# Sharing element-wise work between VectorE and GpSimd, and spreading softmax sums with float16 products, in a two-layer decoder kernel

### Which function is being tuned?

```python
# layer 0, per sequence
x = x + attention(norm(x))            # 16 heads of 32, causal softmax, projections Wq Wk Wv Wo
x = x + grouped_attention(norm(x), context)   # 32 query heads of 16, 8 key/value heads, no projections
x = x + mx_ffn(norm(x))               # weights and activations quantised in blocks of 32
#   _quantize_mx: scale = 2**(floor(log2(max|block|)) - emax), elements rounded to a tiny float
# layer 1, per sequence
B, C, delta_bias = split(norm(x) @ Wx)
delta = softplus(delta_bias[..., :, None] + B[..., None, :])     # 32 heads x 128 states
h_t = exp(delta_t * A) * h_(t-1) + delta_t * delta_t             # scan over 256 rows
y = einsum('blhn,bln->blh', hs, C)                               # the product with C
x = x + ((y[..., None] + xg * Dp) * sigmoid(x @ Wg)) @ Wo
x = x + cross_attention(norm(x), context)                        # 16 heads of 32
x = x + lora_experts(norm(x))
```

### What was edited?

Five things are done together. The reciprocals are written as a float16 part for the high and one for the low half of the 128 rows (two further VectorE operations), and are spread by one 128x128 float16 product in place of four float32 products; the sums carry a factor of 2^-12 to keep them in range. In the quantiser, the multiplication by the inverse scale and the addition of the rounding constant are split in halves of 1024 columns, one on VectorE and one on GpSimd. In the scan sublayer one of four heads is multiplied by C on GpSimd. The low parts of all but one of layer 1's weights are made on GpSimd. The strings of the order are new on every engine, and there are 63 and 85 filler groups in place of 73 and 106. Small changes of buffer sizes, which keep the layout, are left out here.

```diff
+SUMS = 2.0 ** -12
...
+        spread = sb(top, "spread", [P, 2 * DC, P], F16)
+        low_rows = sb(top, "low_rows", [P, 4])
...
-            own(nc.gpsimd.memset(ones_of_four[:, 0, :], 1.0))
+            own(nc.gpsimd.memset(ones_of_four[:, 0, :], SUMS))
...
             for i in range(1, 2 * DC):
-                own(nc.gpsimd.memset(ones_of_four[:, i, i:i + 1], 1.0))
+                own(nc.gpsimd.memset(ones_of_four[:, i, i:i + 2 * DC + 1:2 * DC], SUMS))
...
+            own(nc.gpsimd.memset(spread[:], 0.0))
+            own(nc.gpsimd.memset(low_rows[:], 1.0))
+            for first, keep in ((0, -2 * DC), (2 * DC, 4 * DC - 1)):
+                own.wait()
+                own(nc.gpsimd.affine_select(out=spread[:].rearrange("p a (j d) -> p a j d", j=4),
+                                            in_=spread[:].rearrange("p a (j d) -> p a j d", j=4),
+                                            compare_op=ALU.not_equal, fill=SUMS, base=-first,
+                                            pattern=[[-1, 2 * DC], [-32, 4], [0, 32]], channel_multiplier=1))
+                own(nc.gpsimd.affine_select(out=low_rows[:], in_=low_rows[:], compare_op=ALU.is_ge, fill=0.0, base=keep,
+                                            pattern=[[32 if first else -32, 4]], channel_multiplier=-1 if first else 1))
+            for width in (2, 1):
+                own.wait()
+                own(nc.gpsimd.tensor_tensor(low_rows[:, 0:width], low_rows[:, 0:width], low_rows[:, width:2 * width], ALU.add))
...
+            def pool(self, pool, i):
+                yield
+                w = self.items[i][0]
+                pool.wait_ge(self.high_ready, self.first + i + 1)
+                if i:
+                    pool.wait_ge(self.low_ready, self.first + i)
+                nc.gpsimd.tensor_tensor(w.low, self.staged(i), w.high, ALU.subtract).then_inc(self.low_ready, 1)
+
             def dve(self, dve, i):
                 yield
                 w = self.items[i][0]
                 dve.wait_ge(self.high_ready, self.first + i + 1)
+                if i:
+                    dve.wait_ge(self.low_ready, self.first + i)
                 rows = slice(P - w.low.shape[0], P)
...
+                self.low_part, self.halves = (self.rc[:, P:S].bitcast(F16)[:, P * i:P * i + P] for i in range(2))
...
+                    if n == 0 and half == 0:
+                        pe.wait_ge(done_pool, 30)
...
                     for i in range(2 * TT):
-                        for j in range(4):
-                            at = 32 * j + 2 * TT * half + i
-                            last = nc.tensor.matmul(bank[b][32 * j:32 * j + 32, i * P:(i + 1) * P],
-                                                    ident[:, at:at + 1].broadcast_to([P, HD1]), self.rc[:, 0:P],
-                                                    start=True, stop=True)
+                        last = nc.tensor.matmul(bank[b][:, i * P:(i + 1) * P], spread[:, 2 * TT * half + i, :],
+                                                self.halves, start=True, stop=True)
...
-                nc.vector.reciprocal(self.rc[:, 0:P], bank[self.b[2]][:, 0:P]).then_inc(self.r_ready, 1)
+                if n == 0:
+                    dve.wait_ge(done_pool, 30)
+                own(nc.vector.reciprocal(self.rc[:, 0:P], bank[self.b[2]][:, 0:P]))
+                own.wait()
+                own(nc.vector.tensor_scalar(self.low_part, self.rc[:, 0:P], low_rows[:, 0:1], None, ALU.mult))
+                own.wait()
+                nc.vector.tensor_tensor(self.halves, self.rc[:, 0:P], self.low_part, ALU.subtract
+                                        ).then_inc(self.r_ready, 1)
...
-                mark = own(nc.vector.tensor_scalar(q_inv.bitcast(I16), q_e.bitcast(I16)[:, 0::2], -1.0, float(254 << 7),
-                                                   ALU.mult, ALU.add))
+                nc.vector.tensor_scalar(q_inv.bitcast(I16), q_e.bitcast(I16)[:, 0::2], -1.0, float(254 << 7),
+                                        ALU.mult, ALU.add).then_inc(self.factor_ready, 1)
+                yield
+                dve.wait_ge(self.factor_ready, 2 * i + 1)
+                mark = own(nc.vector.tensor_tensor(blocks(y[:, 0:1024]), blocks(y[:, 0:1024]),
+                                                   broadcast(q_inv[:, 0:1024 // BLOCK], 2, BLOCK), ALU.mult))
                 yield
                 own.wait(mark)
-                mark = own(nc.vector.tensor_tensor(blocks(y), blocks(y), broadcast(q_inv, 2, BLOCK), ALU.mult))
+                dve.wait_ge(self.half_done, 2 * i + 1)
+                mark = own(nc.vector.tensor_scalar(c.bitcast(I32), y.bitcast(I32), EXPONENT, None, ALU.bitwise_and))
                 yield
                 own.wait(mark)
-                mark = own(nc.vector.tensor_scalar(c.bitcast(I32), y.bitcast(I32), EXPONENT, None, ALU.bitwise_and))
-                yield
-                own.wait(mark)
-                mark = own(nc.vector.tensor_scalar(c, c, 0.25, ALIGN / 2, ALU.max, ALU.mult))
-                yield
-                own.wait(mark)
-                mark = own(nc.vector.tensor_tensor(y, y, c, ALU.add))
+                nc.vector.tensor_scalar(c, c, 0.25, ALIGN / 2, ALU.max, ALU.mult).then_inc(self.factor_ready, 1)
+                yield
+                dve.wait_ge(self.factor_ready, 2 * i + 2)
+                mark = own(nc.vector.tensor_tensor(y[:, 0:1024], y[:, 0:1024], c[:, 0:1024], ALU.add))
                 yield
                 n = (1024 if self.units[i][1] == "down" else D) // BLOCK
                 own.wait(mark)
+                dve.wait_ge(self.half_done, 2 * i + 2)
                 if i:
                     dve.wait_ge(self.w_ps, 2 * i)
...
+            def pool(self, pool, i):
+                y, c = self.raw[i % 2][:, 1024:2048], self.c[:, 1024:2048]
+                blocks = y.rearrange("p (n b) -> p n b", b=BLOCK)
+                yield
+                pool.wait_ge(self.factor_ready, 2 * i + 1)
+                nc.gpsimd.tensor_tensor(blocks, blocks, broadcast(self.q_inv[:, 1024 // BLOCK:2048 // BLOCK], 2, BLOCK), ALU.mult
+                                        ).then_inc(self.half_done, 1)
+                yield
+                pool.wait_ge(self.factor_ready, 2 * i + 2)
+                nc.gpsimd.tensor_tensor(y, y, c, ALU.add).then_inc(self.half_done, 1)
...
                     pe.wait_ge(s["hc_ready"], G + 1)
+                    pe.wait_ge(self.half_done, self.halves_before + G + 1)
                     for i in range(HG):
...
                 if n >= 2:
-                    act.wait_ge(s["hc_ready"], NG * (n - 1))
+                    act.wait_ge(s["y_mm"], NG * (n - 1))
...
-                    nc.vector.tensor_tensor(heads, heads, broadcast(self.cs[n % 2][:, :], 1, HG), ALU.mult
+                    nc.vector.tensor_tensor(heads[:, 0:3, :], heads[:, 0:3, :], broadcast(self.cs[n % 2][:, :], 1, 3), ALU.mult
                                             ).then_inc(s["hc_ready"], 1)
+
+            def pool_scan(self, pool, n):
+                s = self.s
+                for g in range(NG):
+                    G = NG * n + g
+                    heads = self.hs[:, G % 2, 3:HG, :]
+                    yield
+                    pool.wait_ge(s["hs_ready"], G + 1)
+                    if g == 0:
+                        pool.wait_ge(s["cs_ready"], n + 1)
+                    nc.gpsimd.tensor_tensor(heads, heads, broadcast(self.cs[n % 2][:, :], 1, 1), ALU.mult
+                                            ).then_inc(self.half_done, 1)
...
-                pe.wait_ge(done_pool, 21)
+                pe.wait_ge(done_pool, 22)
...
-                             in_turn(lambda i: keep_clock(pe, banks, 5, i), 73),
-                             in_turn(lambda i: keep_clock(pe, banks, 2, i), 106))
+                             in_turn(lambda i: keep_clock(pe, banks, 5, i), 63),
+                             in_turn(lambda i: keep_clock(pe, banks, 2, i), 85))
...
-                             in_turn(lambda i: weights_a.dve(dve, i), items_a),
-                             in_turn(lambda i: weights_f.dve(dve, i), items_f))
+                             in_turn(lambda i: weights_a.dve(dve, 3), 1))
...
-                             in_turn(lambda n: lora.norm.pool(pool, own, n)))
+                             in_turn(lambda n: lora.norm.pool(pool, own, n)),
+                             in_turn(lambda i: quantised.pool(pool, i), units),
+                             in_turn(lambda i: weights_a.pool(pool, i + i // 3), items_a - 1),
+                             in_turn(lambda i: weights_f.pool(pool, i), items_f),
+                             in_turn(lambda n: ssm.pool_scan(pool, n)))
...
```

More of the change, by code:

```diff
@@ L88 @@
-    "pool": (
[L89 to L93, removed]
+        "jjjjjjjjjjjjjjjjjjjjjjjjjjjjaajjaaaaaaaaaacaaaaaaaaaaaaaaaaaaaaaacajjjaaajcaaaaacaaaajaaaaajjaaj"
@@ new lines @@
+        "jajjaacjjaaaaaaaacjaajjaaaaaaaaaacaaaaaaabaaaaaaaabaabaabaaacbajjjabakbakakabajaaabacakaaababaja"
```

(77 more changed lines are left out.)

61 lines of the change are left out of this document (3 added, 58 removed).

### What does the profiler show before the change?

The page is one execution under the profiler, slowest core; times in us unless marked ns, Lnnn a source line. Parts: engine busy times, 40 slices in busy tenths (PEclk is TensorE's granted clock), DMA queues, the critical chain, the costliest instruction groups (busy, mean ns, idle before and its releaser), DMA issues.

```text
span 1508.7 us, 33847 instructions
## 1 busy us (share of the span) xinstructions
PE 1382.4 (92%) x13525; PEld 787.1 (52%) x13590; DVE 1285.9 (85%) x1961; ACT 1039.2 (69%) x1888; POOL 448.8 (30%) x519
## 2 busy tenths in 40 slices
PE   6888988999999999999989788999999998989998
PEld 5554545464464554554453444556555555555564
DVE  7999999989699888878797899978789888969753
ACT  3445375574865847675786779996899798979531
POOL 3433052323431513312432340242341314131510
PEclk9899999999999999999999989999999999999999
DMA  6313122201102002002220003202020210202020
GB/s 225 111 57 99 39 69 71 78 16 43 37 15 71 23 29 50 16 9 71 95 65 30 15 2 123 62 7 47 19 57 21 55 51 25 61 2 47 15 57 29
DMA packets 52956, 76.04 MB, mean 50 GB/s; under 512 B 7744, under 2 KB 22592, under 8 KB 52288
## 3 DMA queue, kind: packets, MB, share of 16 engines
q1 hardware_dynamic: 52800, 73.87, 17.2%
HBM read 38.98 MB, written 9.44 MB: 32 GB/s over the span
## 4 chain that ended last, share of the span: by engine, by line
PE 48%; DVE 32%; ACT 9%; issue 6%; POOL 3%; DMA 1%; ACTq 0%; DVEq 0%; POOLq 0%
PE bank L202 17%; PE bank L1200 5%; DVE mix_NM L1089 5%; DVE ssm_HS L1559 3%; PE bank L543 3%; PE bank L1002 2%; PE bank L551 2%; PE bank L1226 2%; PE bank L987 2%; PE bank L531 2%; PE bank L566 2%; DVE ssm_HS L1565 2%; PE bank L504 2%; PE bank L962 1%; DVE attn_NM L692 1%
## 5 line engine op out<-in xcount | busy, mean ns | idle before, releaser
L1062 ACT ACTIVATE mix_P<-bank 128x512 f32<-128x512 f32 x256 | 142.4, 604 | 44.4 <-PE bank L987 43.8
L1089 DVE TENSOR_REDUCE mix_NM<-bank 128x2 f32<-128x512 f32 x256 | 162.7, 681 | 7.5 <-PE bank L962 6.9
L1318 POOL TENSOR_TENSOR ffn_room<-ffn_room 128x512 f32<-128x512 f32 x64 | 91.4, 1429 | 242.3 <-ACT ffn_room L1257 176.9
L742 POOL TENSOR_SCALAR_AFFINE_SELECT cross_P<-cross_P 128x256 f32<-128x256 f32 x128 | 90.7, 718 | 232.6 <-ACT cross_P L651 232.4
L1559 DVE TENSOR_TENSOR_SCAN ssm_HS<-ssm_DA,ssm_DD 128x1024 f32<-128x1024 f32 x64 | 150.8, 2357 | 4.8 <-PE bank L1424 2.6
L742 POOL TENSOR_SCALAR_AFFINE_SELECT attn_P<-attn_P 128x256 f32<-128x256 f32 x128 | 81.8, 652 | 200.7 <-ACT attn_P L651 200.6
L1507 ACT ACTIVATE ssm_DA<-ssm_Z,A_T 128x255 f32<-128x255 f32 x256 | 111.6, 499 | 1.4 <-DVE ssm_HS L1559 1.0
L1957 PE MATMUL bank<-ident 128*128 128x256 bf16 x712 | 103.4, 284 | 0.5 <-DVE XR L724 0.5
L651 ACT ACTIVATE attn_P<-bank 128x384 f32<-128x384 f32 x128 | 64.0, 500 | 44.3 <-PE bank L532 43.1
L651 ACT ACTIVATE cross_P<-bank 128x384 f32<-128x384 f32 x128 | 62.4, 488 | 39.0 <-PE bank L532 38.1
L1565 DVE TENSOR_TENSOR ssm_HS<-ssm_HS,ssm_CS 128x1024 f32<-128x1024 f32 x64 | 81.5, 1273 | 1.0
(11 more groups left out here) (403 smaller groups left out, 4026.4 us busy)
## 6 DMA issues: line engine op xcount, KB each, us to landing
attn_stack<-attn_P SPq DMA_DIRECT2D x96, 128.0 KB, 2.5
cross_stack<-cross_P SPq DMA_DIRECT2D x96, 128.0 KB, 2.4
ffn_room<-f_gate SPq DMA_DIRECT2D x4, 1024.0 KB, 5.3
XR<-x SPq DMA_DIRECT2D x8, 512.0 KB, 7.1
ffn_room<-f_up SPq DMA_DIRECT2D x4, 1024.0 KB, 5.4
ffn_room<-f_down SPq DMA_DIRECT2D x4, 1024.0 KB, 5.4
x_mid<-XR SPq DMA_DIRECT2D x8, 512.0 KB, 3.0
XR<-x_mid SPq DMA_DIRECT2D x8, 512.0 KB, 3.8
```

The lines of the kernel that those rows point to most:

```text
L742: nc.gpsimd.affine_select(out=diagonal, in_=diagonal, compare_op=ALU.is_ge, fill=0.0, base=0, pattern=[[0, 2], [1, P]], channel_multiplier ...
L1062: nc.scalar.activation(self.p[h % 8], bank[b4[h % 2]][:, :], ACT.Exp, scale=HD2 ** -0.5).then_inc(s["p_ready"], 1)
L1089: nc.vector.tensor_reduce(self.nm[:, t, 16 * i + 2 * g:16 * i + 2 * g + 2], bank[b4[u % 3]][:, :].rearrange("p (c k) -> p c k", c=2), AX.X ...
L1318: nc.gpsimd.tensor_tensor(self.inter[q % 2][:, 512 * (g % 2):512 * (g % 2) + 512], self.sg[g % 2], self.up[g % 2], ALU.mult).then_inc(s["i ...
```

### What were the times without the change?

| | |
|---|---|
| median of 3 runs | 1509.86 us (1506.73 to 1512.02) |
| the profiled execution: its own time, its span | 1510.44 us, 1508.7 us |
| busy over the span | TensorE 1382.4 (92%), VectorE 1285.9 (85%), ScalarE 1039.2 (69%), GpSimd 448.8 (30%) |
| 0 to 300 us, quantising and first attentions | TensorE 257.3, VectorE 279.8, ScalarE 148.0, GpSimd 98.7 |
| 300 to 850 us, rest of layer 0 | TensorE 519.0, VectorE 466.2, ScalarE 379.8, GpSimd 172.9 |
| 850 to 1400 us, layer 1 | TensorE 508.0, VectorE 479.7, ScalarE 475.0, GpSimd 154.2 |
| 1400 to 1508 us, the end | TensorE 98.1, VectorE 60.2, ScalarE 36.4, GpSimd 23.0 |
| the chain of waits, by engine | TensorE 48%, VectorE 32%, ScalarE 9%, issue 6%, GpSimd 3%, DMA 1% |
| of it, the spreading of the reciprocals (L566) | 2% |
| weight load of TensorE | 787.1 us (52%), beside the products |

### Did it help?

The edit hardly moved the run time (-0.37%).

The changed kernel takes 1504.04 us (median of 20 runs, 1501.37 to 1508.77), the kernel before 1509.39 us in 20 runs beside it. The ratio is 0.9963, with a 95% interval from 0.9954 to 0.9972: faster, but by 5.4 us where 24 to 26 us were forecast. The execution that was profiled took 1507.57 us, the third longest of the 20 and 3.5 us above their median.

The account below looks back on a forecast made before the run. Bound by engines in turn: VectorE to 300 us, TensorE to 850, then TensorE, VectorE and ScalarE all near 90%. Gains of 10 + 4 + 9 + 3 = 26 us gave 1484 us; predicted 1486 us, range 1464 to 1513.

Parts of the forecast that it names:

- The quantiser: First stage, VectorE: halving multiplication and addition takes 27.7 us off twelve units; most given back to interference, 9 us gained.
- The products with C: Scan sublayer: a quarter of 81.5 us, 20 us, off VectorE, about as much taken back by interference; 3 us gained.
- The interference itself: VectorE beside GpSimd in the buffer memory: about 0.9 us lost in 2 us of overlap.
- The spreading in float16: Attention, TensorE: 15 us off the chain, less about 5 us for two further VectorE operations and waits; 10 us gained.
- The low parts of the weights: Layer 1's weights: they leave VectorE but come later from the slower GpSimd; nothing gained.
- The fillers and the new order: TensorE: 31 filler groups taken out, 18 us of busy time, mostly sitting in waits; 4 us gained.
- The way to the other side: GpSimd's operations stretch VectorE's neighbours and handovers add half a microsecond each, less TensorE's 14 us: 1525 us; slower, chance 0.14.

### Why was the prediction wrong, point by point?

The main cause of the outcome: the two shares of element-wise work on GpSimd, forecast as a gain of 12 us together, cost about 12 us. With both whole on VectorE again and everything else changed, the kernel took 1491.5 us, a ratio of 0.9883 (0.9869 to 0.9898) to the kernel before, where the full change has 0.9963 (0.9954 to 0.9972).

- **The quantiser, forecast at 9 us gained: the step that failed.** With it whole on VectorE the kernel took 1497.2 us, so the halves cost 6.9 us. The saving was real: 55.3 us of VectorE's time became 36.2. But the prediction took only an interference off the saving, and no wait for GpSimd's half, though the next step needs all 2048 columns. The trace has both. VectorE is idle for 14.2 us before the masking and the subtraction, against 0.7 with the whole, and 11.4 us of it are waits for GpSimd. And the halves do not run beside each other: where VectorE's multiplication started first (six units of twelve), GpSimd's half took 2.9 us in place of its undisturbed 1.90, and the pair 3.0 us, where the whole operation on VectorE takes 2.3. Up to the end of the last unit 11.5 us of the 19.1 saved are left in VectorE's busy time, and its idle time is 15.7 us longer.
- **The products with C, forecast at 3 us gained: failed too.** With all four heads on VectorE the kernel took 1498.0 us, so one head of four on GpSimd costs 6.6 us. The share took 25% of the columns off VectorE but 12% of the time (80.6 to 71.0 us), and TensorE's sums, which need all four heads, waited 10.9 us in place of 4.4. That wait was no term of the sum.
- **The interference itself, taken as 0.9 us lost in 2 us of overlap: the direction was right, the form was not.** It was read from one VectorE subtraction of 1024 columns beside two GpSimd products. The first of these products ended at 750.98 us, and the subtraction, started at 750.02, ended at 752.07, 1.09 us after it; the five halves that were held up in the changed kernel ended 1.08 or 1.09 us after GpSimd's. So it is a wait for the operation that started first, and its size hangs on the moment of the start: a VectorE product of 0.96 us took 4.65. By the prediction's own 0.9 us for each of 24 halves, 6 us and not 9 would have been left of the 27.7. The shares of joining and of interference in the 12 us were not separated by a run.
- **The spreading in float16, forecast at 10 us gained: right in mechanism, smaller in size.** With float32 put back the kernel was 6.8 us slower. TensorE's products fell from 32.2 to 11.9 us, but the two further VectorE operations, 32 in all, take 14.6 us (9.3 would be their undisturbed 0.29 us each), three times the 5 us allowed with their waits, and the spreading waits 11.9 us for its operands where it waited 2.1.
- **The low parts of the weights, forecast at nothing.** For those loaded last that is what was measured (1504.8 us with them back on VectorE, against 1504.0). For the earlier ones it is open.
- **The fillers and the new order, forecast at 4 us.** Order and fillers alone, with every operation on its old engine (a longer wait of ScalarE's before it writes C and some constants made at the start stay), took 1512.4 us, a ratio of 1.0028 (1.0015 to 1.0041) to the kernel before: 4.2 us slower and not a gain. The fillers were never put back alone, so their own worth is open. Together with the spreading and the low parts on GpSimd, but without the two shares, they gave 17.7 us, where 14 were forecast for all of these. The two kernels lie 21.9 us apart, 6.8 of it measured for the spreading and 1.7, inside the noise, for the later low parts. The other 13 us or so belong to the earlier weights' low parts, to the places at which they were put back, or to how order and operations fit; no run tells these apart. In the timelines 6.8 us of it arise between 747 and 831 us, where the low parts of layer 1's first weights are made: the kernel with order and fillers alone is 3.8 us behind the one with both shares put back at the start of that stretch, and 10.6 us at its end.
- **The way to the other side.** The prediction named this mechanism, GpSimd's operations stretching their neighbours and each handover adding a wait, with 1525 us (its own terms, half a microsecond for each of 88 operations less 14 us, would have given 1540). It is what happened to the two shares, at 12 us in place of 44 (the cost of a handover was over-sized), and the rest of the change more than paid for it.

Of TensorE's clock: the changed kernel's mean granted clock is 0.976, with both shares put back 0.979, before 0.980 to 0.981. In the profiled execution the clock from 920 to 965 us averages 0.89, with 34.9 us busy of 45, where before it was 1.00 with 39.0 us busy. It was at the lower level, 0.50 (1.2 GHz of 2.4), from 935 to 940 us, after TensorE had been busy for 4.9 us of the ten before. No run holds the clock apart from the waits, so its share of the loss is open.

The Trainium skill, on its page SBUF — State Buffer, section "SBUF: two separate sides", says that VectorE and GpSimd share one pair of ports under "an exclusive lock, not a bandwidth split", taken by GpSimd's operation or by a VectorE operation that has two inputs in the buffer memory or runs in a fast two-port mode, whichever starts first. The trace agrees: VectorE's halves end 1.08 us after GpSimd's, GpSimd's half takes 2.9 us in place of 1.90 behind VectorE's, and GpSimd's subtraction took 5.68 us in place of 4.07 when it started 1.81 us before the end of a scan. The same skill's GPSIMD Engine Reference, section "Key points", calls VectorE about twice as fast for element-wise work; here, undisturbed, GpSimd takes 1.90 and 2.35 us for 1024 columns and VectorE 1.22, a factor of 1.6 and 1.9.

### What carries over to other kernels?

Before work is split between VectorE and GpSimd, look in the trace whether the two run beside each other at all. Here products from the buffer memory did not, so the times of the shares add up (1.2 and 1.9 us, where the whole takes 2.3), and a GpSimd operation also holds up other work of VectorE's (a small operation of 0.29 us took up to 2.06). Then ask what needs both parts: where the next step joins them, the split loses, however busy VectorE is, unless other work that is not held up fills the gap. A change of several parts needs each part undone by itself: here a gain of 17.7 us and a loss of about 12 us stood in one result of 5.4.

### What did the runs show of the hardware?

- A VectorE product of two inputs that started inside a GpSimd operation did not run at half speed beside it but ended a fixed time after it: 1.08 or 1.09 us for 1024 columns (five halves of the quantiser), 0.81 to 0.83 us for 768 (14 products with C, the longest 4.65 us in place of 0.96). In the kernel before it was so too, with a subtraction of 1024 columns that VectorE started at 750.02 us: the first of these two GpSimd products ran from 749.71 to 750.98 us, and the subtraction ended at 752.07.

```profile
L1318 POOL TENSOR_TENSOR ffn_room<-ffn_room x2: 1272/1698/2125, 749.7 to 751.1; 128x512 f32<-128x512 f32 x2
```

- A one-input VectorE operation of 128x128 from float32 to float16 is hit in the same way: 286 ns in the median, and 0.96, 1.88 and 2.06 us where it started inside a GpSimd operation, each time ending 0.08 us after it.
- A reduction over the free axis is not held up: the 40 of 128x1024 in the changed kernel took 1.20 to 1.22 us each, also the one from 764.46 us, which ran from start to end inside a GpSimd subtraction (762.23 to 766.32 us).
- Identical code ended the first stage 4.7 us apart in two executions (327.4 and 332.1 us). A single timeline carries a few microseconds of this, and the ratios of several runs were needed to say what a part is worth.
